# Low parts of the window tokens and of the rotated queries and keys, made by GpSimd instead of VectorE

## The edit

GpSimd takes over both subtractions. The waits, the operands and the semaphores that announce them are the same; each subtraction keeps its place in the list of steps, on GpSimd's queue instead of VectorE's. In `stack` it stands behind the addition that GpSimd makes already.

```diff
@@ windows, block.gpsimd
-            pipeline(pool, WINDOW_ORDERS, WINDOW_AHEAD, WINDOW_LOOP, {"dct": dct})
+            def to_channels(p, i):
+                pool.wait_ge(xh_done[p], i + 1)
+                nc.gpsimd.tensor_tensor(xl[:], affine[:], xh[:], ALU.subtract).then_inc(xl_done[p], 1)
+
+            pipeline(pool, WINDOW_ORDERS, WINDOW_AHEAD, WINDOW_LOOP, {"dct": dct, "to_channels": to_channels})
@@ windows, block.vector
-            def to_channels(p, i):
-                dve.wait_ge(xh_done[p], i + 1)
-                nc.vector.tensor_tensor(xl[:], affine[:], xh[:], ALU.subtract).then_inc(xl_done[p], 1)
@@ images, block.gpsimd
             def stack(p, i):
                 pool.wait_ge(rope_b, count(p, i, 4, 4))
                 nc.gpsimd.tensor_tensor(rot[:], rot[:], turned[:], ALU.add).then_inc(rot_done, 1)
+                pool.wait_ge(rot_hi, count(p, i, 1, 1))
+                nc.gpsimd.tensor_tensor(rl[:], rot[:], rh[:], ALU.subtract).then_inc(rot_lo, 1)
@@ images, block.vector
-            def stack(p, i):
-                dve.wait_ge(rot_hi, count(p, i, 1, 1))
-                nc.vector.tensor_tensor(rl[:], rot[:], rh[:], ALU.subtract).then_inc(rot_lo, 1)
```

More of the change, by code:

```diff
@@ L766, in _ @@
             pipeline(dve, WINDOW_ORDERS, WINDOW_AHEAD, WINDOW_LOOP, {
-                "dct": dct, "normalise": normalise, "to_channels": to_channels, "values": values, "queries": queries,
-                "scores": scores, "turn": turn, "weigh": weigh, "out_channels": out_channels, "project": project,
-                "conv": conv, "weights": weights})
+                "dct": dct, "normalise": normalise, "values": values, "queries": queries, "scores": scores, "turn": turn,
+                "weigh": weigh, "out_channels": out_channels, "project": project, "conv": conv, "weights": weights})
 def images(nc, a, out, k):
@@ L1346, in _ @@
                       ("statistics", QKV): statistics(1, t2, t2_done), ("to_channels", QKV): qkv_channels,
-                      "rotate": rotate, "stack": stack, "values": values, "scores": scores, "turn": turn,
+                      "rotate": rotate, "values": values, "scores": scores, "turn": turn,
                       "weigh": weigh, "out_split": out_split, "out_project": out_project,
```

## The program it belongs to

```python
x = _L0_conv_ref(x, ...)       # LayerNorms, two window attentions, convolutions, batch norm, MLP
t = _to_tokens(x)              # 8 images x 256 tokens x 256 channels
t = t + _L1_attn_ref(_ln_t(t), L1_attn_w_qkv, L1_attn_w_out)
    # q = q * cos + _rotate_half(q) * sin ; k the same ; 16 heads of 16, causal softmax
t = t + _L1_ffn_ref(_ln_t(t), L1_ffn_gate_w, L1_ffn_expert_w)
x = _from_tokens(t, x)
```

## Baseline

| what | value |
|---|---|
| time, median of 2 runs | 858.27 us (855.45 to 861.1) |
| profiled execution: time, span | 862.86 us, 861.1 us |
| TensorE / VectorE / ScalarE / GpSimd busy | 76% / 66% / 42% / 12% |
| granted TensorE clock, mean | 0.865 |
| low parts xl, all in the window stage | 8, first at 35.0 us, last at 308.1 us |
| low parts rl, all in the image stage | 8, first at 423.7 us, last at 776.1 us |
| of these eight rl, on the chain that ended last | 6 |
| share of that chain: ks from the DRAM scratch, spill of rl | 6%, 2% |

### One profiled run, no edit

The page is one execution under the profiler, slowest core; times in us unless marked ns, Lnnn a source line. Parts: engine busy times, 40 slices in busy tenths (PEclk is TensorE's granted clock), DMA queues, the critical chain, the costliest instruction groups (busy, mean ns, idle before and its releaser), DMA issues.

```text
span 861.1 us, 19808 instructions
## 1 busy us (share of the span) xinstructions
PE 655.8 (76%) x8560; PEld 553.5 (64%) x8560; DVE 567.4 (66%) x1300; ACT 362.2 (42%) x770; POOL 100.0 (12%) x117
## 2 busy tenths in 40 slices
PE   5556697988979797744557579697886969798767
PEld 4445586877868686633446468486675958676655
DVE  2276778677687867211337476886777887876764
ACT  3244343343443443112427446564644747443520
POOL 0000000000000000022312212221212213010000
PEclk8567899999999899976868889889797997978897
DMA  5120301101010000030130303013040220304000
GB/s 187 49 69 2 109 14 47 35 14 36 14 36 2 2 3 2 2 73 1 34 41 26 50 2 62 25 32 57 1 85 4 46 42 22 55 2 74 2 13 13
DMA packets 28262, 29.67 MB, mean 34 GB/s; under 512 B 1936, under 2 KB 22544, under 8 KB 28048
## 3 DMA queue, kind: packets, MB, share of 16 engines
q1 hardware_dynamic: 28176, 28.41, 14.3%
HBM read 22.11 MB, written 6.29 MB: 33 GB/s over the span
## 4 chain that ended last, share of the span: by engine, by line
PE 20%; DVE 15%; DMA 8%; ACT 8%; SPq 2%; POOL 2%; issue 1%; DVEq 0%; POOLq 0%; ACTq 0%
PE ps L212 13%; DMA ks<-rope_scratch 6%; ACT prob L1110 4%; DVE mx L1250 3%; DVE e2l L1260 2%; PE ps L992 2%; SPq L875 2%; DMA rope_scratch<-rl 2%; PE ps L891 2%; PE ps L980 1%; DVE st L1188 1%; DVE tn L1200 1%; DVE cl L1206 1%; ACT e2h L1117 1%; DVE acc L1330 1%
## 5 line engine op out<-in xcount | busy, mean ns | idle before, releaser
L1110 ACT ACTIVATE prob<-ps,nmx 128x128 f32<-128x128 f32 (+1 forms) x256 | 83.1, 436 | 108.1 <-DVE nmx L1254 108.0
L212 PE MATMUL ps<-secondh,ch 128*128 128x256 f16 (+1 forms) x352 | 96.2, 279 | 13.5 <-DVE cl L1206 10.9
L212 PE MATMUL ps<-secondh,cl 128*128 128x256 f16 (+1 forms) x352 | 95.8, 278 | 0.0
L212 PE MATMUL ps<-secondl,ch 128*128 128x256 f16 (+1 forms) x352 | 95.6, 278 | 0.0
L212 PE MATMUL ps<-yh,wconvh 128*128 128x256 f16 x288 | 81.6, 283 | 2.7 <-DVE yl L751 2.7
L212 PE MATMUL ps<-yh,wconvl 128*128 128x256 f16 x288 | 81.6, 283 | 0.0
L212 PE MATMUL ps<-yl,wconvh 128*128 128x256 f16 x288 | 81.1, 282 | 0.0
L1250 DVE TENSOR_REDUCE mx<-ps 128x2 f32<-128x512 f32 (+1 forms) x96 | 60.5, 681 | 28.3 <-PE ps L983 28.2
L992 PE MATMUL ps<-cst,prob 128*128 128x128 f32 x384 | 61.6, 313 | 8.2 <-ACT prob L1110 7.2
L1260 DVE TENSOR_TENSOR e2l<-ps,e2h 128x512 f16<-128x512 f32 x96 | 60.2, 682 | 9.6 <-ACT e2h L1117 9.3
L1330 DVE SCALAR_TENSOR_TENSOR acc<-ps,gate,acc 128x256 f32<-128x256 f32 x112 | 48.6, 477 | 24.6 <-PE ps L212 24.6
(11 more groups left out here) (182 smaller groups left out, 1959.7 us busy)
## 6 DMA issues: line engine op xcount, KB each, us to landing
weights_stage<-in_second SPq DMA_DIRECT2D x6, 684.0 KB, 4.1
qs<-rope_scratch SPq DMA_DIRECT2D x48, 64.0 KB
ks<-rope_scratch SPq DMA_DIRECT2D x48, 64.0 KB
weights_stage<-in_wconv SPq DMA_DIRECT2D x6, 384.0 KB, 3.6
xw<-in_xw SPq DMA_DIRECT2D x8, 256.0 KB, 2.8
xc<-in_xc SPq DMA_DIRECT2D x8, 256.0 KB, 3.5
rope_scratch<-rh SPq DMA_DIRECT2D x8, 256.0 KB, 2.3
rope_scratch<-rl SPq DMA_DIRECT2D x8, 256.0 KB, 2.3
```

Of the source, the lines that this page charges most:

```text
L212: last = nc.tensor.matmul(out_ap, lhs[x], rhs[w], start=done == 0, stop=done == n - 1)
L1110: last = nc.scalar.activation(prob[:, c0:c0 + keys], psum[p][:, c0:c0 + keys], ACT.Exp, scale=SOFTMAX_SCALE, bias=nmx[:, m:m + 1])
```

## Measured

New time over old: 1.0070, so slower.

The kernel after takes 865.45 us (median of 27 runs, 857.51 to 878.25); the kernel before, run beside it, takes 860.34 us (26 runs, 851.5 to 872.24). The ratio is 1.0070, with a 95% interval of 1.0042 to 1.0099: 6.0 us slower (3.6 to 8.5) on the 858.27 us from which the prediction counts. 863 us was forecast, with 856 to 869.

What follows compares the result with a forecast made beforehand. Time was set by the rl-spill-load-score chain in the image stage and TensorE's two uncovered xl waits in the window stage. Links add 5.4 + 1.8 = 7.2 us, about 2 us returns: about +5 on 858.3, so 863 us (856 to 869).

Steps and rivals of the forecast that it cites:

- The price of one subtraction: Both stages: each moved subtraction takes 2.13 us on GpSimd, as hl does, against VectorE's 1.22 us; each link grows 0.90 us.
- No queue formed on GpSimd: GpSimd, 12% busy, has no other work due behind rl, so moved subtractions would not queue there.
- rl, six times 0.90 us: Image stage: six of eight rl lie on the chain that ended last, adding 6 x 0.90 = 5.4 us.
- xl covered in the steady state: Window stage: TensorE runs a convolution half before the first product reading xl, so a later xl costs nothing there.
- xl bare twice, 2 x 0.90 = 1.8 us: Window stage: two of eight xl hold TensorE up at the pipeline's ends, where no convolution intervenes, adding 1.8 us.
- VectorE's 19.6 us of freed time: Both stages: VectorE is freed of 16 x 1.22 = 19.6 us, of which perhaps 2 us survives as saving.
- The strongest way to the other side: Image stage: eight images each regain 1.22 us and loads absorb the 0.90 us; near 851 us; no separate chance given.
- The net forecast of +5 us: Whole kernel: 7.2 us of longer links less perhaps 2 us given back, about +5 us on 858.3 us.

## Afterwards

### Why the prediction was right, and where a step was not

**Main cause.** The change makes two subtractions 0.90 us longer where others wait for them, and gives back less than that on the path. With both moved the kernel is 0.70% slower (0.42 to 0.99), about 6 us. The larger part by price is rl, the low part of the rotated queries and keys: GpSimd takes 2.13 us for what VectorE does in 1.22 us, and the spill to DRAM, the loads back and the next scores follow in line. With that subtraction preceded by two more of its kind, 5.3 us of longer link per image, the kernel took 902.8 us against 862.5 us: 40 us paid where 42 us were added. That a delay of 0.90 us is paid like one of 5.3 us is inferred. With rl alone moved the ratio was 1.0121 (1.0037 to 1.0205), so it costs something; but single traces do not resolve it, since the seven steps from the first rl to the last took 352.2 and 357.3 us with rl on GpSimd, and 352.5 to 361.3 us in five traces with it on VectorE. The smaller part is xl in the first two images, about 3 us, which the traces do show.

**The price of one subtraction: right.** It was taken from another low part of the same form that GpSimd made already, 2128 ns, and both moved ones came out at a median of 2128 ns. A start 0.05 us later behind ScalarE's high part came on top, so each link grew by 0.95 us. No queue formed on GpSimd, as predicted: it waited for the high part ahead of all sixteen. The Trainium skill, "GPSIMD Engine Reference", section 4.1 on engine selection, puts elementwise operations of two inputs on GpSimd at about twice VectorE's time; here it is less, 2128 against 1225 ns, 1.74 times.

**rl, six times 0.90 us: right as a count, its price not measured alone.** The prediction counted the six of eight that stood on the chain that ended last. In the kernels before and after alike, the load of ks is what the first scores wait for last in six images; in the third and the sixth it is VectorE's accumulation of the experts (acc). On the chain of the kernel after stand five rl. With the subtraction tripled it is eight of eight by both counts: a long delay brings every image onto the path. So the gross price lies between 6 x 0.90 = 5.4 us and 8 x 0.90 = 7.2 us.

**xl covered in the steady state: right, with less room than was thought.** In the six images behind the first two, the products that read xl started 1.76 us after it was ready, and 0.81 us after with GpSimd. A delay of 0.90 us fits. One of 5.3 us did not: TensorE then waited in all eight images, 38.2 us in place of 6.2 us, and the kernel took 905.5 us against 866.0 us.

**xl bare twice, 2 x 0.90 = 1.8 us: the term that was mis-sized.** The waits did grow by about 0.85 us each. (They are both at the start of the pipeline, in the first two images; the prediction said at its ends.) But the stretch with these two images grew by 3.4 us: 79.3 us in the mean of four traces with VectorE, 82.8 us in three with GpSimd (2.9 us with a fifth trace, of an execution of 882.2 us). The rest, about half, is TensorE's clock. The first product behind the second wait, before and after (in brackets TensorE's wait in us and what ended it):

```profile
75.94 0.24 PE L212 MATMUL ps<-wvh,xh 128*64 128x128 f16 x1 [1.80 <-DVE xl L670]
78.53 0.24 PE L212 MATMUL ps<-wvh,xh 128*64 128x128 f16 x1 [2.64 <-POOL xl L637]
```

The products right behind that wait, a stretch of the kernel before (bounds, length, busy us and count of TensorE, weight loads, VectorE, ScalarE and GpSimd, then the granted clock, where 1.00 is 2.4 GHz and 0.50 is 1.2 GHz, DMA share and GB/s):

```profile
75.94:78.73 2.79, 2.79 (x95) 2.79 (x96) 2.60 (x7) 0.66 (x2) 0.00 (x0) 1.00 0.04 9
```

The same products in the kernel after:

```profile
78.53:82.95 4.42, 4.42 (x96) 4.42 (x96) 0.75 (x2) 0.66 (x2) 0.00 (x0) 0.61 0.03 6
```

These 96 products took 2.79 us before and 4.42 us after. It is a matter of odds and not of a rule: two of the four traces with xl on VectorE also had about 4.4 us here, and so had all three with GpSimd. In the mean of these traces the products behind the two waits took 1.5 us more in all, which with the waits makes the 3.4 us.

**VectorE's 19.6 us of freed time is worth about 2 us: neither shown nor refuted.** It is not worth 19.6 us, since the kernel became slower. In the window stage much of it turned into waits: VectorE's idle time ahead of the convolution's statistics, in the first 345 us, rose from 17.4 to 26.6 us. The gross prices, 5.4 to 7.2 us for rl and 3.4 us for xl, add up to 8.8 to 10.6 us, and 6.0 us (3.6 to 8.5) were measured; a few microseconds given back would close this, but that is a remainder and no measurement. The run that was to measure them kept VectorE busy with the same subtraction, and thereby lengthened GpSimd's own from 2.13 to 3.17 us.

**The strongest way to the other side** (each image gets the full 1.22 us back, and the loads have slack, 851 us) is excluded by the ratio, and slack for the whole 0.90 us by the 40 us paid for 42 us of added link, which leave an estimated 0.6 us per image at most.

**What stays open.** How the 6 us divide. Measured alone, moving xl gave a ratio of 1.0087 and moving rl 1.0121, more together than the 1.0070 of both. With xl moved in only the six covered images, the ratio was 1.0040 (1.0003 to 1.0078), though the medians give 0.9993 and the traces show no cost in that stage (192.6 against 192.5 us from the third to the eighth image): which runs are counted weighs as much here as the effect that is sought. The net forecast of +5 us came near the measured 6 us in part by luck, because its errors went opposite ways: the cost of xl was set too low by 1.6 us, and perhaps that of rl by up to 1.8 us, and what comes back would be 2.8 to 4.6 us where 2 us were assumed.

### What to carry to other kernels

Ask of a subtraction, before it moves to a slower engine, how long the reader's next start lies behind its end: with 1.76 us of room, 0.90 us opened no wait and 5.3 us did. Where the result feeds a serial line of spill, load and product, next to no room was found. Ask too what the relieved engine waits for next: freed time that turns into waits brings little. To find whether a link is on the path when the effect is below the spread of single runs, make it several times as long and read the step from image to image in the trace. But a long delay also opens waits that the short one leaves closed, as it did for xl in six images, so it shows that a link can bind, and not what the short delay costs.

### What was not expected of the hardware

- A longer wait of TensorE can cost more than itself. Behind a wait of 2.64 us in place of 1.80 us, the 96 products took 4.42 us at a granted clock of 0.61 in place of 2.79 us at 1.00, though two of four traces with the shorter wait were as slow. Behind waits of 3.6 us, products of 4.56 us took 5.9 to 7.2 us.
- GpSimd and VectorE subtracting the same two SBUF tiles at the same time: the one that starts second pays. In seven images VectorE was 0.04 us ahead, and GpSimd's operation took 3.17 us instead of 2.13 us; in the eighth GpSimd was 0.30 us ahead and kept its 2.13 us, and VectorE's took 2.91 us instead of 1.23 us. The Trainium skill, "GPSIMD Engine Reference", section 1, says that GpSimd shares its SBUF interfaces with VectorE and names VectorE instructions with two SBUF inputs as a source of contention; the trace agrees. In the kernel after, neither moved subtraction took more than 2.132 us.
- GpSimd's older work holds VectorE up as well, and not equally in each execution. In the kernel after, one of VectorE's small scalings (nmx, median 0.16 us) took 1.23 us beside GpSimd's 128x512 operation xc. Instructions of VectorE at least 0.3 us above the median of their kind, all of them beside GpSimd, were four with 3.1 us of excess in the trace before, nine with 7.9 us in the one after, and eight with 7.4 us in one with rl on VectorE. Whether this excess lies on the path was not tested.
- The stretch that holds the loads of the stacked queries and keys varies widely: from the end of rl to the first scores 13.4 to 17.8 us in the kernels before and after, with no change in what is loaded, in the twelve images where these loads are what the scores wait for last.
